# Work moved between engines and steps in three stages of a four-layer kernel: layer-1 gate and attention, layer-2 attention, layer-3 attention

## What was changed

- Layer 1, feed-forward: the two small loads for the gate are issued ahead of the four large weight loads and have a semaphore of their own; PE waits for the large ones ahead of the first expert. The attention of a group moves from among the q, k, v experts of the next group to among the output experts of the group before.
- Layer 2, attention: POOL makes the product of marks and key numbers; DVE takes its minimum and makes the one-hot one step later (`place`). The 16-head attention runs two steps later; the update of x is split into `add_x` and `stats_x`, one step apart, and `spread_v` moves to another step.
- Layer 3, attention: ACT makes the copies of queries and values, and the distance of each key from the middle of its window as one absolute value; POOL keeps the product of keys and head mask and one comparison in place of four operations. The factor that forbids a key moves into the matrix that PE multiplies the mask with.

```diff
 # layer 3, attention_core
@@ gpsimd
             def prepare(t, j):
-                if mask and mask.copy:
-                    mask.copy(pool, t, par, s.score_psum)
+                if mask:
+                    mask.make(pool, t, par, s.score_psum)
                 wait(pool, s.score_psum, t - 1)
                 pool.tensor_tensor(kbd[:, par], ..., ALU.mult)
-                pool.tensor_copy(qT[:, par], r.qT[:, bass.ds(P * t, P)]).then_inc(s.q_ready, 1)
-            def prepare_v(t, j):
-                wait(pool, s.o_psum, t - 1)
-                wait(pool, s.q_ready, upto(t + 3, k.NT))
-                for p in range(2):
-                    pool.tensor_copy(vbd[...], r.v2[...]).then_inc(s.v_ready, 1)
-                    pool.wait_ge(s.v_ready, 2 * t + 1 + p)
-            pipeline(pool, k.NT, [(5, copy_mv), (2, add_bias), (0, prepare), (2, prepare_v)], unroll=TG)
+            pipeline(pool, k.NT, [(5, copy_mv), (2, add_bias), (0, prepare)], unroll=TG)
@@ tensor
+                pe.wait_ge(s.qT_ready, t + 1)
-                        pe.matmul(scores[:, a], k.identb[:, :], rhs, start=True, stop=False, skip_group_check=True)
+                        pe.matmul(scores[:, a], never[:, :], rhs, start=True, stop=False, skip_group_check=True)
@@ scalar
-            pipeline(act, k.NT, [(2, copy_pT), (1, exp)], unroll=TG)
+            act.activation(never[:, :], k.ident, ACT.Copy, scale=NEG).then_inc(s.never_ready, 1)
+            act.wait_ge(s.cleared, 1)
+            def copy_q(t, j):
+                wait(act, s.score_psum, t - 1)
+                act.copy(qT[:, j % 2], r.qT[:, bass.ds(P * t, P)]).then_inc(s.qT_ready, 1)
+                if mask:
+                    mask.distance(act, t, j % 2)
+            def copy_v(t, j):
+                wait(act, s.o_psum, t - 1)
+                for p in range(2):
+                    act.copy(vbd[...], r.v2[...]).then_inc(s.v_ready, 1)
+            pipeline(act, k.NT, [(0, copy_q), (2, copy_v), (2, copy_pT), (1, exp)], unroll=TG)
@@ layer-3 mask
-            pool.tensor_tensor(away[:, :], k.count64, r.segments[...].to_broadcast([P, S]), ALU.subtract).then_inc(made, 1)
-            pool.wait_ge(made, 2 * t + 1)
-            pool.tensor_scalar(far[:, :], away[:, :], float(-LOOKBACK), NEG, ALU.is_lt, ALU.mult)
-            pool.tensor_scalar(away[:, :], away[:, :], 0.0, NEG, ALU.is_gt, ALU.mult).then_inc(made, 1)
-            pool.wait_ge(made, 2 * t + 2)
-            pool.tensor_tensor(mask_b[:, par], away[:, :], far[:, :], ALU.add).then_inc(ready, 1)
+            act.activation(off[:, par], middle[:, :], ACT.Abs, bias=r.segments[:, bass.ds(t, 1)], scale=-1.0).then_inc(measured, 1)
+            pool.wait_ge(measured, t + 1)
+            pool.tensor_scalar(away[:, par], off[:, par], LOOKBACK / 2, None, ALU.is_gt).then_inc(ready, 1)

 # layer-1 feed-forward
+            sp.dma_start(sim[:, 0, :], k.dram["L1_ffn_sim_matrix"]).then_inc(s.gate_weights, 16)
+            sp.dma_start(gates[:, :], k.dram["L1_ffn_gates"]).then_inc(s.gate_weights, 16)
             for n, name in enumerate("qkvo"):
                 sp.dma_start(w[:, n], k.dram[f"L1_ffn_{name}_proj"]).then_inc(s.weights, 16)
-            sp.dma_start(sim[:, 0, :], k.dram["L1_ffn_sim_matrix"]).then_inc(s.weights, 16)
-            sp.dma_start(gates[:, :], k.dram["L1_ffn_gates"]).then_inc(s.weights, 16)
@@ tensor, step
-                    if e == 3 and live(2):
-                        score(n - 2)
-                    if e == 8 and live(2):
-                        turn_p(n - 2)
-                    if e == 11 and live(2):
-                        weigh(n - 2)
                     if live(1):
                         qkv(n - 1, e)
-                if live(2):
-                    for e in range(E):
+                for e in range(E):
+                    if e == 3 and live(1):
+                        score(n - 1)
+                    if e == 12 and live(1):
+                        turn_p(n - 1)
+                    if e == 15 and live(1):
+                        weigh(n - 1)
+                    if live(2):
                         out(n - 2, e)
@@ vector, step
-                    if e == 7 and live(2):
-                        centre(n - 2)
-                    if e == 9 and live(2):
-                        normalise(n - 2)
-                if live(2):
-                    for e in range(E):
+                for e in range(E):
+                    if e == 6 and live(1):
+                        centre(n - 1)
+                    if e == 9 and live(1):
+                        normalise(n - 1)
+                    if live(2):
                         weigh_ao(n - 2, m(2), e)

 # layer-2 attention
@@ gpsimd
+            def number(at, u):
+                pool.wait_ge(s.hot_chain, at + 2)
+                wait(pool, s.hot_ready, at)
+                pool.tensor_tensor(numbers[:, :, :], marks[:, :, :], count, ALU.mult).then_inc(s.numbered, TG)
-            pipeline(pool, k.NT, [(16, copy_mv), (9, at_group(keep_q))], unroll=RING, behind=8)
+            pipeline(pool, k.NT, [(6, at_group(number)), (10, at_group(keep_q)), (19, copy_mv)], unroll=RING, behind=8)
@@ tensor
-            pipeline(pe, k.NT, [(12, score), (13, turn), (15, project), (14, weigh), ...
+            pipeline(pe, k.NT, [(14, score), (15, turn), (17, project), (16, weigh), ...
@@ vector
             def choose(at, u):
                 go(dve.tensor_reduce(top[:, :], choice, AX_X, ALU.max))
                 go(dve.tensor_tensor(marks[:, :, :], choice, wide(top[:, :]), ALU.is_equal))
-                go(dve.tensor_tensor(marks[:, :, :], marks[:, :, :], count, ALU.mult))
-                go(dve.tensor_reduce(index[:, :], marks[:, :, :], AX_X, ALU.min))
+            def place(at, u):
+                dve.wait_ge(s.numbered, at + TG)
+                go(dve.tensor_reduce(index[:, :], numbers[:, :, :], AX_X, ALU.min))
                 for b in range(2):
                     last = dve.tensor_tensor(hot[rows, :, rows], count[rows], wide(index[:, :])[rows], ALU.is_equal)
-            pipeline(dve, k.NT, [(12, centre), (14, normalise), (15, new_x), (6, at_group(choose)), (8, at_group(store_v)),
-                                 (10, at_group(spread_v))],
+            pipeline(dve, k.NT, [(14, centre), (16, normalise), (17, add_x), (6, at_group(choose)), (7, at_group(place)),
+                                 (8, at_group(store_v)), (18, stats_x), (15, at_group(spread_v))],
```

More of the change, by code:

```diff
@@ L37 @@
 Residents = namedtuple("Residents", "qT kT v2 segments")
-Mask = namedtuple("Mask", "rhs copy", defaults=(None,))
+Mask = namedtuple("Mask", "rhs make distance prepare")
 OneHot = namedtuple("OneHot", "top index hot")
@@ L796, in attention_core @@
         s = sems(nc, ctx, name, "biased xn_ready stats_chain stats_ready mv_copied weights cleared q_ready v_ready score_psum max_ready "
-                 "centred exp_ready pT_psum pT_ready o_psum rec_ready o_ready y_psum")
+                 "centred exp_ready pT_psum pT_ready o_psum rec_ready o_ready y_psum qT_ready never_ready")
+        never = sb("never", [P, P], BF16)
         wo = sb("wo", [P, D])
@@ L872, in _ @@
             pe.wait_ge(s.weights, 16 * 2)
+            pe.wait_ge(s.never_ready, 1)
             def score(t, j):
@@ L935, in exp @@
                 act.activation(all_heads, all_heads, ACT.Exp, scale=softmax_scale).then_inc(s.exp_ready, 1)
-            pipeline(act, k.NT, [(2, copy_pT), (1, exp)], unroll=TG)
+            act.activation(never[:, :], k.ident, ACT.Copy, scale=NEG).then_inc(s.never_ready, 1)
+            act.wait_ge(s.cleared, 1)
+            def copy_q(t, j):
+                wait(act, s.score_psum, t - 1)
+                settle(act, k)
+                act.copy(qT[:, j % 2], r.qT[:, bass.ds(P * t, P)]).then_inc(s.qT_ready, 1)
+                if mask:
+                    mask.distance(act, t, j % 2)
+            def copy_v(t, j):
+                par = j % 2
+                wait(act, s.o_psum, t - 1)
+                settle(act, k)
+                for p in range(2):
+                    act.copy(vbd[64 * p:64 * p + 64, par].rearrange("p b (a e) (f n) -> p (b a) (e f) n", e=2, f=2)[:, :, 0:4:3, HD * p:HD * p + HD],
+                             r.v2[64 * p:64 * p + 64, bass.ds(2 * t, 2), :].rearrange("p b (a e n) -> p (b a) e n", e=2, n=HD))\
+                        .then_inc(s.v_ready, 1)
+            pipeline(act, k.NT, [(0, copy_q), (2, copy_v), (2, copy_pT), (1, exp)], unroll=TG)
         @block.vector
@@ L1111, in new_x, with add_x, stats_x @@
     def new_x(self, dve, t, r):
+        self.add_x(dve, t, r)
+        self.stats_x(dve, t, r)
+    def add_x(self, dve, t, r):
+        k, s = self.k, self.s
+        if r % TG < TG - 1:
+            return
+        x = k.x[:, bass.ds(t - TG + 1, TG), :]
+        dve.wait_ge(s.y_psum, t + 1)
+        if self.bias is not None:
+            dve.wait_ge(s.biased, t + 1)
+        dve.tensor_tensor(x, x, self.y_psum, ALU.add).then_inc(s.xn_ready, TG)
```

(65 more changed lines are left out.)

27 lines of the change are left out of this document (5 added, 22 removed).

## The computation

```python
x = x + _L0_xattn_ref(...); x = x + _L0_ffn_ref(...); x = x + _L1_xattn_ref(...)
x = x + _L1_ffn_ref(_layernorm(x), sim_matrix, gates, q_proj, k_proj, v_proj, o_proj)
x = x + _L2_xattn_ref(_layernorm(x), ctx_1024, Wq, Wkv, Wc)
x = x + _L2_ffn_ref(...)
x = x + _L3_xattn_ref(_layernorm(x), ctx_1024, q_pos_ids, kv_pos_ids, seg_id, Wq, Wkv, Wo)
x = x + _L3_ffn_ref(...)

# layer 1, feed-forward: 16 experts weighed by a gate rw, with an attention between them
rw = _gating(hidden_states, sim_matrix, gates).reshape(b, t, E)
q = jnp.einsum('btc,ech,bte->bth', hidden_states, q_proj, rw)      # k and v alike
attn = jax.nn.softmax(jnp.where(causal[None], q k^T * scale, -jnp.inf), axis=-1)
out = jnp.einsum('bth,ehc,bte->btc', attn v, o_proj, rw)

# layer 2, attention: each query picks the one context row that scores highest
idx = jnp.argmax(jnp.einsum('bld,bmd->blm', qp, kv), axis=-1)
mem = jnp.take_along_axis(kv, idx[..., None], axis=1)              # then 16-head attention over mem

# layer 3, attention: a window of five keys
keep = (kidx <= seg_id) & (kidx >= seg_id - LOOKBACK)              # LOOKBACK = 4
scores = jnp.where(keep[:, None], scores, -jnp.inf)
```

## The kernel as it stood

| stage | stretch, us | PE | DVE | ACT | POOL | PEclk |
|---|---|---|---|---|---|---|
| layer-1 feed-forward | 1500 to 1550 | 49.95 | 25.64 | 4.32 | 1.89 | 1.00 |
| layer-2 attention | 1900 to 1950 | 40.73 | 36.66 | 29.62 | 1.61 | 0.90 |
| layer-2 attention | 1950 to 2000 | 40.89 | 36.70 | 29.21 | 1.61 | 0.86 |
| layer-3 attention | 2800 to 2850 | 38.62 | 40.10 | 20.60 | 33.43 | 0.93 |

### Profiler output for the unedited kernel

How to read it: one execution, slowest core, us unless ns; L and a number is a source line. 1 busy time by engine, 2 the same in 40 slices (tenths; PEclk the granted TensorE clock), 3 DMA queues, 4 the chain that set the end, 5 groups by cost and what they waited for, 6 DMA issues and landing times. The chain is left out here.

```text
span 3211.1 us, 66655 instructions
## 1 busy us (share of the span) xinstructions
PE 2643.7 (82%) x24651; PEld 1759.5 (55%) x24686; DVE 2083.1 (65%) x5077; ACT 1277.0 (40%) x1968; POOL 518.9 (16%) x941
## 2 busy tenths in 40 slices
PE   4867679995999999999997888877979776777357
PEld 3634346663566566566664555555657554555227
DVE  6789769993454554554544677776840386877784
ACT  3558768870000000000001656553543343443264
POOL 0012210000000000000000000001421434666204
PEclk9988789997999999999998888887999898999789
DMA  3110000002311311211210000000013220000001
GB/s 91 30 61 1 0 25 15 13 7 106 106 53 55 105 53 60 98 53 64 94 53 12 15 11 10 10 1 29 27 34 105 79 62 3 0 0 0 8 0 52
DMA packets 55129, 128.60 MB, mean 40 GB/s; under 512 B 9669, under 2 KB 21317, under 8 KB 53962
## 3 DMA queue, kind: packets, MB, share of 16 engines
q1 hardware_dynamic: 47466, 106.36, 10.0%
q0 software_dynamic: 7520, 20.34, 2.1%
HBM read 109.37 MB, written 17.30 MB: 39 GB/s over the span
## 5 line engine op out<-in xcount | busy, mean ns | idle before, releaser
L1418 PE MATMUL banks<-l1f_xe,l1f_w 128*128 128x512 f32 x1024 | 486.1, 597 | 10.7 <-DVE l1f_xe L1617 10.7
L1617 DVE TENSOR_TENSOR l1f_xe<-l1f_hT,l1f_rwb 128x512 f32<-128x512 f32 x256 | 173.5, 693 | 299.4 <-PE banks L1420 276.9
L1420 PEld LDWEIGHTS banks<-l1f_w,l1f_xe 128*128 128x128 f32 x2048 | 269.1, 192 | 123.0 <-issue 123.0
L1623 DVE TENSOR_TENSOR l1f_ae<-l1f_aoT,l1f_rwb 128x512 f32<-128x512 f32 x256 | 172.8, 691 | 160.2 <-PE banks L1448 155.7
L1420 PE MATMUL banks<-l1f_w,l1f_xe 128*128 128x128 f32 x2048 | 269.9, 275 | 0.0
L1418 PEld LDWEIGHTS banks<-l1f_xe,l1f_w 128*128 128x128 f32 x1024 | 177.0, 192 | 141.4 <-issue 126.8
L1448 PE MATMUL banks<-l1f_ae,l1f_w 128*128 128x512 f32 x512 | 225.0, 598 | 1.4 <-DVE l1f_ae L1623 1.4
L214 POOL COPY x<-xn 128x512 f32 (+1 forms) x16 | 9.8, 611 | 972.1 <-DVE xn L1647 972.1
L1448 PEld LDWEIGHTS banks<-l1f_ae,l1f_w 128*128 128x128 f32 x512 | 97.0, 192 | 118.1 <-issue 115.9
L1097 DVE TENSOR_REDUCE l2a_top<-banks 128x16 f32<-128x1024 f32 x64 | 78.3, 1224 | 64.8 <-PE banks L1044 64.3
L1044 PE MATMUL banks<-l2a_kbd,l2a_qT 64*64 64x512 f32 x512 | 82.2, 715 | 45.6 <-DVE l2a_prob L1100 45.6
(11 more groups left out here) (499 smaller groups left out, 6197.7 us busy)
## 6 DMA issues: line engine op xcount, KB each, us to landing
l1f_rwb<-l1f_shares SPq DMA_DIRECT2D x128, 512.0 KB, 4.5
l0a_ctxT<-in_ctxT SPq DMA_DIRECT2D x16, 256.0 KB, 2.6
l2f_sent<-l0f_zero SPq DMA_DIRECT2D x4, 1024.0 KB, 7.0
l1a_ctxT<-in_ctxT SPq DMA_DIRECT2D x16, 256.0 KB, 2.6
l2c_ctxT<-in_ctxT SPq DMA_DIRECT2D x16, 256.0 KB, 2.6
l2e_rows<-l2f_sent SPq DMA_DIRECT2D x16, 256.0 KB, 2.9
l2f_answers<-l2e_y POOLq DMA_DIRECT2D x16, 256.0 KB, 2.7
l3p_ctxT<-in_ctxT SPq DMA_DIRECT2D x16, 256.0 KB, 2.6
```

The costliest lines, as they stand in the source:

```text
L1418: pe.matmul(bank, w[:, n, e, :], xe[:, e % NB, :], start=(e == 0), stop=(e == E - 1))
L1420: last = pe.matmul(v_bank[:, D * j:D * j + D], xe[:, e % NB, P * j:P * j + P], w[:, 2, e, :], start=(e == 0 and j == 0), stop=(e == E - 1) ...
L1617: dve.tensor_tensor(xe[:, e % NB, :], hT[:, m, :], rwb[:, m, e, :], ALU.mult).then_inc(s.xe_ready, 1)
L1623: dve.tensor_tensor(ae[:, e % NB, :], aoT[:, m, :], rwb[:, m, e, :], ALU.mult).then_inc(s.ae_ready, 1)
```

## Forecast, written ahead of the run

POOL was taken to pace layer 3, a crowded DVE step layer 2, late gate loads layer 1's start. Layer 3 32, layer 2 28, gate 10, less 9 for the moved attention: 61 us, so 3155 us, range 3122 to 3188.

## Measured

Change in run time: -2.3%.

The changed kernel takes 3140.91 us (3140.12 to 3145.72) where the kernel before took 3216.3 us (3213.81 to 3218.95) in the same comparison: a ratio of 0.9769, 95% interval 0.9752 to 0.9786, 75 us less. The profiled execution has a span of 3138.6 us against 3211.1.

The account below looks back on a forecast made before the run.

Parts of the forecast that it names:

- 28 us forecast: Layer-2 attention: 16 x 2.1 = 34 us from waits and faster work, less some 6 us for a longer pipeline.
- All three terms: Layer 2: 1.1 us a group from waits, about 1 us from less half-speed work, some 6 us lost to a longer pipeline.
- The step that a one-hot standing behind the next centring would still be waited for: Layer 2: the one-hot stands behind the next centring and division on DVE, so part of its wait stays.
- 32 us forecast: Layer-3 attention: a tile falls from 5.00 to about 4.5 us, 64 x 0.5 = 32 us saved.
- the tile: 4.5 us forecast: Layer-3 attention: filling most of DVE's waits for PE's scores puts a tile at about 4.5 us.
- Filling "most of" DVE's waits for the scores: Layer 3: DVE loses 24.6 us to PE's scores in 40 tiles, 0.62 us each; most of that gets filled.
- POOL sets the pace: Layer 3: POOL waits for PE only 4.3 us in 200, PE 44.8 us for POOL; the change leaves POOL under 2 us a tile.
- ACT took the load as forecast: Layer 3: ACT goes from 2.1 to some 3.3 us busy a tile and stays below DVE.
- 10 us forecast: Layer-1 gate: its chain starts 11.4 us after DVE was ready; loads issued first return 10 us.
- 9 us of loss forecast: Layer 1: moving the attention has nothing to win, since PE is never idle in between; 9 us lost.
- the wait behind the softmax: Layer 1: DVE's softmax stands among its output products, costing 0.6 us of PE wait a group.
- The way to a slower kernel: ACT holds layer 3's scores, layer 2's one-hot wait grows, layer 1 loses 1.5 us a group: 3230 us; slower: 0.03.

Follow-up runs that it names:

- the fastest form: Layer-2 part on the kernel before, product of marks and key numbers on DVE, one-hot made in the step of the key choice: 3137.29 us, ratio 0.9765.

## Afterwards

### Why the prediction was right, and where its steps missed

The prediction said 3155 us in a range of 3122 to 3188, 61 us faster; the kernel takes 3140.91 us, 75 us faster. The direction and the causes by stage hold. The touched stages gave 59.8 us in the trace against the 61 forecast, but in other shares: layer 2 gave more and layer 3 less than forecast, so the closeness of the two sums is in part luck. Another 12.7 us came from outside these stretches, where the forecast had nothing.

**The main cause is the spacing of DVE's work in the layer-2 attention.** The layer-2 part alone, put on the kernel before, makes it 37 us shorter by span, more than half of the result. Before, DVE did the update of x, the key choice, the one-hot and the spreading of the values in the same one of every four steps, and PE waited for the one-hot and then for the next centring. With these taken apart the scores' wait for the centring fell from 22.5 to 3.6 us in 200. What kept PE back was not DVE's total but that it came all at once: DVE was busy 36.7 us of 50 before, and 44.2 to 44.8 of 50 in the fastest form, in which PE is held up least.

The parts of this stage can be taken one by one, by the stretch from the first to the last turn. With the update of x split and moved, the spreading of the values moved and the attention two steps later, but the product left on DVE and the one-hot still made in the step of the key choice, it took 328.5 us in place of 401.6: 73.1 us less. Making the one-hot a step later gave 43.7 us of that back (372.2 us), and the product on POOL took off 13.5 (358.7). How the 73.1 us divide among the jobs moved together was not measured.

**Layer 2: 28 us forecast, 32.6 measured in place.** The forecast was 1.1 us a group from waits, 1.0 us from less work at half clock, and 6 us lost to a longer fill. It spread the one-hot's wait of 11.9 us over eight groups where the trace has seven. From first to last turn a group took 25.5 us before and 22.8 after (401.6 and 358.7 us over 63 tiles, times four). PE was busy 20.8 us of the first and 20.1 of the second, so waits gave 2.0 us and faster work 0.7; the fill cost 10.3 us, of which about 2 come from layer 1. All three terms were mis-sized, and the errors of the first and the last in part cancel. The step that a one-hot standing behind the next centring would still be waited for was right: 2.4 us a group, more than the 1.7 before. That it would also be the dearest part of the new spacing was not seen. With the product on DVE, and the one-hot made in the step of its choice in place of a step later, the stretch from first to last turn fell from 372.2 to 328.5 us, with all else equal. The one-hot had moved and its reader had not: PE turns it in the same step as before, and so waited in that very step for a centring, a division and the one-hot. PE's busy time a group was about 18.7 us there: the clock stayed at 1.00, where a single gap of 2.4 us before the one-hot had been followed by scores of 1.99 us in place of 1.09. So the two parts that the change is named for pull against each other: POOL's product gains 13.5 us (372.2 to 358.7), measured with the one-hot a step later, where it lies in the chain that PE waits for; the step's delay, measured with the product on DVE, costs 43.7. The product on POOL with the one-hot in the same step was not tried, nor was a one-hot a step later with PE's turn of it a step later too; so it is open whether the delay itself costs, or only the delay without its reader.

**Layer 3: 32 us forecast, 22.2 measured.** That POOL kept the scores waiting is right: with the layer-3 part alone the stretch fell from 315.4 to 293.7 us, and POOL's waits for PE rose from 4.3 us to 67.7 in 200. The mis-sized term is the tile: 4.5 us forecast, 4.65 measured. DVE is busy 43.2 us of 50, so 4.0 us a tile, and the rest is the round trip: the next scores start when a centring ends, and in the step with the update of x they start late. Filling "most of" DVE's waits for the scores left 10.1 us in 43 tiles, beside 6.3 before the division, which the forecast left out. And "POOL sets the pace" by its total was too simple. The forecast counted only POOL's waits for PE; before the change POOL also stood 21.0 us in 200 before its copy of the statistics. And with only the value copies taken from it, POOL had, as an estimate from its copies and waits, 3.9 us a tile left (5.0 less 1.1), under the 4.65, yet the stretch fell to 305.6 and not to about 295. What still counted was POOL's order: its copy of the statistics holds the next tile's preparation until DVE is done with them, and PE then waits up to 3.5 us, once in four tiles. ACT took the load as forecast: 32.9 us of 50, 3.1 us a tile, against 3.3.

**Layer 1's gate: 10 us forecast, 9.8 measured.** The chain starts 0.55 us after DVE is free, not 11.44, and nothing behind it took the time back.

**Layer 1's attention among the output experts: 9 us of loss forecast, 4.8 to 6.8 measured.** The direction is right; the mis-sized term is the wait behind the softmax, taken as 0.6 us a group and 0.29 in the trace. With the attention put back among the q, k, v experts and all else changed, the stretch was 969.7 us again in place of 974.4, and the way from there into layer 2 2.1 us shorter. The bare attention at the end did only move to the start, where PE waits 3.83 us for the first softmax and then works at half clock (eight products of the attention take 2.07 us, where they take 1.05 in a later group).

**Outside the sum.** 3.7 us between layer 2's feed-forward and layer 3's attention, 1.9 us in that feed-forward and 6.4 us in the last stage have no cause in the diff. With the layer-2 part alone the stretch up to the feed-forward's end was 3.4 us shorter, so that piece goes with layer 2. The 3.7 us go with neither part: with the layer-2 part alone it was 0.7 us, with the layer-3 part alone 0.3. Their cause is open.

The 6.4 us in the last stage can be placed. From its first to its last output product the stage took 63.0 to 63.9 us in four of the eight kernels and 70.8 to 71.9 in the others. Its length does not go with one part: 71.3 with the layer-2 part alone, 63.0 with the same part and its product on DVE. In every trace DVE multiplies a 128x2048 tile 16 times there and POOL adds a bias to a 128x512 tile 16 times. Where POOL's addition falls on DVE's multiplication, the multiplication takes 2.43 to 2.62 us, and elsewhere 1.23 us, without an exception in 128 cases. The long form has seven such meetings and the short form one. Before the change:

```profile
3159.30 2.55 DVE L2398 TENSOR_SCALAR l3d_f<-l3d_f 128x2048 f32<-128x2048 f32 x1 [1.45 <-ACT l3d_f L2385]
3159.47 1.28 POOL L206 TENSOR_TENSOR xb<-x,l3f_b_out 128x512 f32<-128x512 f32 x1
```

and after it:

```profile
3086.79 1.29 POOL L206 TENSOR_TENSOR xb<-x,l3f_b_out 128x512 f32<-128x512 f32 x1
3088.61 1.23 DVE L2428 TENSOR_SCALAR l3d_f<-l3d_f 128x2048 f32<-128x2048 f32 x1 [1.45 <-ACT l3d_f L2415]
```

Six meetings at 1.3 us are 7.8 us of DVE, as an estimate from these rows, against the 6.4 us by which the stage grew shorter. What brings a trace into one form or the other is open, and with one trace for each kernel it is not shown whether it belongs to the kernel or to the execution. No run was made for it. Nothing shows that the change earned these 6.4 us.

**The way to a slower kernel** needed ACT to hold up layer 3, the one-hot's wait to eat the gain of layer 2, and 1.5 us a group lost in layer 1. Only the second showed, in small: 0.7 us a group more.

### What to carry to other kernels

Where two engines wait for each other in turn, look at what one of them does in each step of the period, not at its share: here 73% busy held up PE, because three once-a-group jobs fell in one step. When jobs are spread, ask what a moved result now stands behind in its engine's order, and whether its reader has moved with it; the one-hot moved behind a centring and a division cost more than the engine switch that went with it gave. An in-order copy of small results on a helper engine can hold all its later preparation, and relief of that engine's load doesn't reach this. And when a stage that was not touched changes its length, compare the duration of one and the same instruction in both traces: here a collision of two engines shows there, and in no wait.

### What the runs showed of the hardware

- In the layer-2 attention the clock fell behind the longer gaps of PE and not behind the shorter ones. With the whole change PE idled 2.41 us before the one-hot, and the next eight score matmuls took 1.99 us, at a granted clock of 0.50 (1912.4 to 1915.8 us). All eight gaps of 2.35 to 2.42 us from 1850 to 2050 us were followed by such a stretch. With the one-hot in the step of its choice the longest gaps were 1.54 to 1.79 us; none was followed by one, the scores took 1.09 us and the granted clock was 1.00 throughout. The two durations are near the two levels of the clock, 1.2 and 2.4 GHz. The Trainium skill, TensorE: Matmul & The Clock Gate, section "What's actually happening", says that the throttled state is the default and activity releases it; the traces agree in direction.
- A product of two SBUF tiles on DVE was slowed by POOL's work beside it. In the kernel before, the product of marks and key numbers (128x256) took 0.82 us at 1900.70, while POOL copied 128x512 from 1900.64 to 1901.25; in the run with all of the choice in one step, where no copy of POOL's fell on it, it took 0.42 us. The 16 such products of the kernel before follow the overlap: 0.42 us with up to 0.13 us of it, 0.57 to 0.61 with 0.30 to 0.33, 0.82 with 0.55. The Trainium skill, GPSIMD Engine Reference, section "1. Specifications", names contention with DVE instructions of two SBUF inputs; these rows agree. On POOL the same product took 0.73 us.
- A multiplication of one SBUF tile by a scalar on DVE (128x2048) is slowed as well: 2.43 to 2.62 us with POOL's addition of 128x512 inside it (1.28 us), 1.23 us without, in 128 of 128 cases over eight traces. POOL's issue of a store beside it did not slow it: 1.23 us at 3162.87 before the change, with the issue from 3163.32 to 3164.40.
- The absolute value on ACT beside the exponential cost 345 ns (128x64), and from 2636 to 2936 us, with 64 exponentials and 62 such values between them, the trace shows no table load. The Trainium skill, ScalarE: Activation LUTs, section "Table sets: the hidden batching unit", counts it among the cheap functions in every set; the trace agrees.
